# Weighted sum of the previous batch in one block, its normalising factors carried through DRAM

## The edit

The weighted sum of all eight heads of batch n-1 runs as one block in slot 2 of step n, with `probs_t` doubled to two batches. The reciprocals are written into the first 16 columns of a 128 by 128 tile, transposed by one TensorE transposition, moved by ScalarE into `zrow` (16 rows), stored to a DRAM tensor `zd` and read back with each row repeated for 32 partitions, straight into `zt`. GpSimd's repetition is gone. SyncE's order is a first quarter of the stacking, the sums out, the store, the sums back, the other three quarters, the load of x. On TensorE the graph aggregation moves from slot 1 to slot 0, ahead of the transposition of h1, and they change PSUM banks; on VectorE and ScalarE several pieces change slots, the statistics of x among them (slot 2 to slot 0). Semaphores not shown follow these moves.

```diff
-        zinv = sb("zinv", [P, C, H])
-        zrep = sb("zrep", [P, C, H, HD])
-        probs_t = sb("probs_t", [P, H, C, N])
+        zinv = sb("zinv", [P, P])
+        zrow = sb("zrow", [H * C, P])
+        zd = nc.dram_tensor("zd", [2, J, G * C * P], f32, kind="Internal").ap()
+        probs_t = sb("probs_t", [P, 2, H, C, N])
...
-            def stack(b):
+            def sums_out(b):
+
+                wait(sp, zrow_ready, b.count(1, 1))
+                wait(sp, zt_in, b.count(16, -16))
+                sp.dma_start(zd[b.slot(2), :, :].rearrange("j (e p) -> (j e) p", p=P),
+                             zrow[:, :]).then_inc(zd_out, 16)
+
+            def sums_back(b):
+
+                wait(sp, zd_out, b.count(16, 16))
+                wait(sp, attn_f, b.count(1, 0))
+                sp.dma_start(zt[:, :, :].rearrange("p g n -> p (g n)"),
+                             zd[b.slot(2), :, :].unsqueeze(1).broadcast_to([J, HD, G * C * P])).then_inc(zt_in, 16)
+
+            def stack(b, quads=range(J)):
 
                 p = b.slot(2)
...
-                for u in range(2):
-                    stack(Batch(u))
+                stack(Batch(0))
 
             def step(b, n):
+                if has(n, 1):
+                    stack(b.plus(1), range(0, 1))
+                if has(n, -1):
+                    sums_out(b.plus(-1))
                 if has(n, -2):
                     store(b.plus(-2))
+                if has(n, -1):
+                    sums_back(b.plus(-1))
+                if has(n, 1):
+                    stack(b.plus(1), range(1, J))
                 if has(n, 5):
 
                     nxt = b.plus(5)
@@ -269,8 +290,6 @@
                     if n is not None and n <= 2:
                         wait(sp, xb_ready, nxt.count(1, -3))
                     load_x(nxt)
-                if has(n, 2):
-                    stack(b.plus(2))
 
...
-            def replicate_sums(b):
-
-                wait(pool, zinv_ready, b.count(1, 1))
-                wait(pool, zt_mm, b.count(1, 0))
-                nc.gpsimd.tensor_tensor(
-                    zrep[:, :, :, :].rearrange("p c h d -> p (c h) d"),
-                    zinv[:, :, :].rearrange("p c h -> p (c h)").unsqueeze(2).broadcast_to([P, C * H, HD]),
-                    ones[:, :].unsqueeze(1).broadcast_to([P, C * H, HD]), ALU.mult).then_inc(zrep_ready, 1)
...
 
                 wait(dve, pt_mm, b.count(H, h + 1))
-                wait(dve, pv_mm, b.count(G, h // HG + 1 - G))
-                nc.vector.tensor_copy(probs_t[:, h, :, :], pt_ps[h % 2][:, :, :]).then_inc(pt_out[h % 2], 1)
+                wait(dve, pv_mm, b.count(1, -1))
+                nc.vector.tensor_copy(probs_t[:, b.slot(2), h, :, :], pt_ps[h % 2][:, :, :]).then_inc(pt_out[h % 2], 1)
 
             def invert_sums(b):
                 wait(dve, exp_ready, b.count(H, H))
-                wait(dve, zrep_ready, b.count(1, 0))
-                nc.vector.reciprocal(zinv[:, :, :],
-                                     zsum[:, b.slot(2), :, :].rearrange("p h c -> p c h")).then_inc(zinv_ready, 1)
+                wait(dve, zt_mm, b.count(1, 0))
+                nc.vector.reciprocal(
+                    zinv[:, 0:H * C].rearrange("p (j g c) -> p j g c", g=G, c=C),
+                    zsum[:, b.slot(2), :, :].rearrange("p (g j) c -> p j g c", g=G)).then_inc(zinv_ready, 1)
 
             def normalise(b):
 
-                wait(dve, zt_ready, b.count(1, 1))
-                wait(dve, pv_mm, b.count(G, G))
+                wait(dve, zt_in, b.count(16, 16))
+                wait(dve, pv_mm, b.count(1, 1))
                 wait(dve, attn_lo, b.count(1, 0))
                 nc.vector.tensor_tensor(attn[:, :, :], o_ps[:, :, :], zt[:, :, :], ALU.mult).then_inc(attn_f, 1)
 
@@ -571,25 +580,25 @@
                     if h in (2, 4) and has(n, 0):
                         move_probs(b, h - 1)
 
...
-                    if h == 4 and draining(n):
+                    if h == 5 and draining(n):
                         normalise(b.plus(-1))
                     find_min(b, n, h + 2)
+                    if h == 0 and has(n, 4):
+                        stats_x(b.plus(4))
                     if h == 0 and draining(n):
                         attention_residual(b.plus(-2))
+                    if h == 1 and has(n, 3):
+                        high_part(b.plus(3), yt_s, yt, yt_f, out0_mm, yt_hi)
                     if h == 1 and has(n, 2):
                         high_part(b.plus(2), h1t_s, h1t, h1t_f, v_mm, h1t_hi)
-                    if h == 2 and has(n, 3):
-                        high_part(b.plus(3), yt_s, yt, yt_f, out0_mm, yt_hi)
-                    if h == 2 and has(n, 4):
-                        stats_x(b.plus(4))
-                    if h == 4 and has(n, -1):
+                    if h == (5 if draining(n) else 4) and has(n, -1):
                         if not draining(n):
                             normalise(b.plus(-1))
                         if n == B:
                             split(b.plus(-1), attn_s, attn, attn_f, out1_mm, attn_hi, attn_lo)
                         else:
                             high_part(b.plus(-1), attn_s, attn, attn_f, out1_mm, attn_hi)
-                    if h == 5 and has(n, 2):
+                    if h == 4 and has(n, 2):
                         qk_high_part(b.plus(2), 0)
                     if h == 5 and has(n, 3):
                         graph_residual(b.plus(3))
@@ -598,11 +607,12 @@
                         move_probs(b, 6)
                     if h == 6 and has(n, 4):
                         high_part(b.plus(4), h0_s, h0, h0_f, yt_mm, h0_hi)
+                    if h == 7 and has(n, 0):
+                        move_probs(b, 7)
                     if h == 7 and has(n, 2):
                         qk_high_part(b.plus(2), 1)
                     if h == 7 and has(n, 0):
                         invert_sums(b)
-                        move_probs(b, 7)
...
+            def move_sums(b):
+
+                wait(act, zt_mm, b.count(1, 1))
+                wait(act, zd_out, b.count(16, 0))
+                nc.scalar.activation(zrow[:, :], d_ps[0][0:H * C, 0, 0:P], ACT.Copy).then_inc(zrow_ready, 1)
...
+                    if h == 5 and has(n, 0) and not draining(n):
+                        move_probs(b, 4)
+                    if h == 5 and has(n, 2):
+                        qk_move(b.plus(2), 0, bqs)
+                    exponentials(b, n, h + 1)
+                    if h == 5 and has(n, 0) and draining(n):
+                        move_probs(b, 4)
+                    if h == 3 and has(n, 0):
+                        move_probs(b, 2)
+                    if h == 1 and has(n, 3):
                         move_yt(b.plus(3))
-                    exponentials(b, n, h + 1)
-                    if h in (3, 5) and has(n, 0):
-                        move_probs(b, h - 1)
+                    if h == 1 and has(n, 2):
+                        move_h1t(b.plus(2))
+                    if h == 1 and has(n, -1):
+                        move_sums(b.plus(-1))
                     if h == 7 and has(n, 2):
                         move_v(b.plus(2))
                     if h == 0 and has(n, 0):
                         move_probs(b, 0)
-                    if h == 0 and has(n, 2):
-                        move_h1t(b.plus(2))
-                    if h == 3 and has(n, -1):
-                        move(b.plus(-1), zt[:, :, :], d_ps[0], zt_mm, attn_f, zt_ready)
-                    if h == 4 and has(n, 2):
-                        qk_move(b.plus(2), 0, bqs)
...
             def transpose_sums(b):
 
-                wait(pe, zrep_ready, b.count(1, 1))
+                wait(pe, zinv_ready, b.count(1, 1))
+                nc.tensor.transpose(d_ps[0][:, 0, 0:P], zinv[:, :], ident[:, :]).then_inc(zt_mm, 1)
+
+            def weighted(b):
+
+                wait(pe, v_ready, b.count(1, 1))
+                for half in range(2):
+                    wait(pe, pt_out[half], b.count(HG, HG))
+                wait(pe, attn_f, b.count(1, 0))
                 for g in range(G):
                     for c in range(C):
-                        last = nc.tensor.transpose(
-                            d_ps[0][:, g, P * c:P * (c + 1)],
-                            zrep[:, c, HG * g:HG * (g + 1), :].rearrange("p h d -> p (h d)"), ident[:, :])
-                last.then_inc(zt_mm, 1)
-
-            def weighted(b, g):
-
-                wait(pe, v_ready, b.count(1, 1))
-                for half in range(2):
-                    wait(pe, pt_out[half], b.count(HG, 2 * (g + 1)))
-                if g == 0:
-                    wait(pe, attn_f, b.count(1, 0))
-                for c in range(C):
-                    for j in range(HG):
-                        h = HG * g + j
-                        last = nc.tensor.matmul(o_ps[HD * j:HD * (j + 1), g, :],
-                                                v_sb[:, b.slot(4), c, HD * h:HD * (h + 1)],
```

(73 more changed lines are left out.)

## The computation

```python
h = relu(layernorm(x))
x = x + einsum('nm,bmd->bnd', adj, h) @ W0 + b0
h = relu(layernorm(x))
q, k, v = (h @ W + bias for each of Wq, Wk, Wv), in 8 heads
scores = q @ k.T / sqrt(32) + (1 - adj) * -1e9
attn = softmax(scores)
x = x + (attn @ v, heads side by side) @ Wo + bo
```

## Where the time went without the edit

| | before |
|---|---|
| three runs, us | 593.28, 593.5, 596.29 |
| median, us | 593.5 |
| profiled execution: its own time, us | 594.53 |
| its span in the trace, us | 591.9 |
| TensorE matmul busy, us (share) | 563.3 (95%) |
| VectorE busy, us (share) | 520.5 (88%) |
| ScalarE busy, us (share) | 495.8 (84%) |
| GpSimd busy, us (share) | 435.7 (74%) |
| packets of SyncE's queue, share of 16 DMA engines | 58.7% |
| TensorE's share of the chain that ended last | 90% |

### Its profile

One profiled execution on the slowest core, in us unless ns is written; L12 is line 12 of the kernel. 1 busy time (PEld: TensorE's weight loads), 2 busy tenths in 40 slices (PEclk: granted clock), 3 DMA queues, 4 the chain that ended last, 5 costly groups with the idle time before them and its releaser, 6 DMA issues.

```text
span 591.9 us, 17197 instructions
## 1 busy us (share of the span) xinstructions
PE 563.3 (95%) x5128; PEld 510.7 (86%) x5128; DVE 520.5 (88%) x1752; ACT 495.8 (84%) x1545; POOL 435.7 (74%) x544
## 2 busy tenths in 40 slices
PE   3778999999999999999999999999999999999985
PEld 3678899999999999999999999999999999998863
DVE  5788999998899999889999989999998999988884
ACT  4368988889898888989889898988889889887882
POOL 4765888787778878777888777788777778875311
PEclk9899999999999999999999999999999999999999
DMA  6057666556766556676655667665566766645660
GB/s 213 0 117 176 144 143 152 145 146 163 178 144 158 139 144 155 158 178 142 163 146 134 160 155 179 144 166 145 134 157 153 179 149 160 148 117 141 150 158 36
DMA packets 52971, 86.85 MB, mean 147 GB/s; under 512 B 10256, under 2 KB 11792, under 8 KB 52880
## 3 DMA queue, kind: packets, MB, share of 16 engines
q1 hardware_dynamic: 52736, 85.50, 58.7%
q10 hardware_dynamic: 144, 0.26, 0.1%
HBM read 10.23 MB, written 8.39 MB: 31 GB/s over the span
## 4 chain that ended last, share of the span: by engine, by line
PE 90%; DVE 4%; ACT 3%; issue 2%; DMA 1%; POOL 1%; DVEq 0%; ACTq 0%; POOLq 0%
PE d_ps L776 45%; PE pt_ps L842 18%; PE s_ps L830 12%; PE o_ps L866 10%; PE d_ps L851 2%; PE d_ps L802 2%; ACT probs L685 2%; DMA xt<-in_x_dram 1%; ACT h L642 0%; DVE s_ps L513 0%; DVE qk_s L464 0%; DVE h1t_s L450 0%; DVE attn L535 0%; POOL rs L306 0%; DVE st L470 0%
## 5 line engine op out<-in xcount | busy, mean ns | idle before, releaser
L685 ACT ACTIVATE probs<-s_ps,nmax 128x256 f32<-128x256 f32 x512 | 238.3, 474 | 44.0 <-DVE nmax L513 42.5
L513 DVE CUSTOM_DVE_ANT_0 s_ps<-s_ps,far 128x256 f32<-128x256 f32 x512 | 206.2, 447 | 33.8 <-PE s_ps L830 33.0
L842 PE MATMUL pt_ps<-ident,probs 128*128 128x128 f32 x1024 | 154.0, 273 | 6.9 <-ACT probs L685 5.0
L842 PEld LDWEIGHTS pt_ps<-ident,probs 128*128 128x128 f32 x1024 | 117.4, 140 | 10.6 <-ACT probs L685 9.7
L830 PE MATMUL s_ps<-qk_st 128*128 128x256 f32 x512 | 113.0, 302 | 0.4 <-ACT probs L685 0.4
L685 ACT ACTIVATION_READ_ACCUMULATOR probs<-s_ps,nmax 128x1 f32 x512 | 103.8, 203 | 0.0
L830 PEld LDWEIGHTS s_ps<-qk_st 128*128 128x128 f32 x512 | 78.2, 190 | 25.4 <-issue 24.9
L296 POOL TENSOR_TENSOR qk_s<-qk_f,qk_s 128x512 fp32r<-128x512 f32 x60 | 77.1, 1284 | 26.9 <-DVE qk_s L458 26.9
L522 DVE COPY probs_t<-pt_ps 128x512 f32<-128x512 f32 x128 | 85.5, 668 | 3.7 <-PE pt_ps L842 3.7
L695 ACT ACTIVATE probs_t<-pt_ps 128x512 f32<-128x512 f32 x128 | 77.5, 605 | 5.4 <-PE pt_ps L842 5.2
L513 DVE DVE_READ_ACCUMULATOR2_ANT nmax<- 128x1 f32 x512 | 70.9, 139 | 0.0
(11 more groups left out here) (76 smaller groups left out, 1049.2 us busy)
## 6 DMA issues: line engine op xcount, KB each, us to landing
qk_st<-qk_s SPq DMA_DIRECT2D x512, 128.0 KB, 2.4
xt<-in_x_dram SPq DMA_DIRECT2D x32, 256.0 KB, 3.3
out_dram<-x SPq DMA_DIRECT2D x32, 256.0 KB, 2.6
adj_nat<-in_adj_dram ACTq DMA_DIRECT2D x1, 256.0 KB, 3.8
w_in<-in_L_gnn_weight_dram SPq DMA_DIRECT2D x1, 256.0 KB, 3.9
w_in<-in_L_gnn_Wq_dram SPq DMA_DIRECT2D x1, 256.0 KB, 5.7
w_in<-in_L_gnn_Wk_dram SPq DMA_DIRECT2D x1, 256.0 KB, 6.7
w_in<-in_L_gnn_Wv_dram SPq DMA_DIRECT2D x1, 256.0 KB, 6.3
```

The costliest lines, as they stand in the source:

```text
L513: last = nc.vector.tensor_tensor_reduce(bank[:, c, :], bank[:, c, :], far[:, c, :], 1.0, BIG, ALU.add, ALU.min, nmax[:, b.slot(2), h, c:c ...
L685: last = nc.scalar.activation(probs[:, h % 4, c, :], s_ps[h % S_BANKS][:, c, :], ACT.Exp, bias=nmax[:, b.slot(2), h, c:c + 1], scale=-1.0, ...
L842: last = nc.tensor.transpose(pt_ps[h % 2][:, d, P * c:P * (c + 1)], probs[:, h % 4, c, P * d:P * (d + 1)], ident[:, :])
```

## Measured

Change in run time: +28.7%.

The changed kernel takes 764.8 us (median of four runs, 760.3 to 767.7) against 593.4 us: 1.287 times the time, 95% interval 1.279 to 1.295. It is 171 us slower, where 10 us less were forecast.

The account below looks back on a forecast made before the run. TensorE was taken to bound the steady steps, at about 17.2 us a batch. Saving 0.5 us a step gave 577.5 us; adding 2 us for the factors' return and 4 us for waits gave near 583.5 us, range 573 to 599.

Parts of the forecast that it names:

- the price of the round trip through DRAM: Factors' return after the last batch: two transfers of some 2.4 us each replace on-chip work, about 2 us once.
- The way to the other side: Late x or factors hold VectorE, delaying projection splits; TensorE waits 0.8 us each step: 603 us; slower by over 0.5%: 0.18.
- The saving on TensorE: Three transpositions go, about 0.35 us a step; one weighted-sum block saves 0.15 to 0.2; 16 us over 32 steps.
- The concern about SyncE: Load of x goes out later; VectorE waits up to 1 us, TensorE sees 0.1 to 0.2 us a step: 4 us.

Follow-up runs that it names:

- old factors: The changed kernel with `zt` doubled and VectorE multiplying with the factors of the batch before, the read back issued as it is: 623.4 us, ratio 1.047.

## Looking back

### Why the prediction was wrong

**The main cause.** The read that repeats the factors from DRAM over 128 partitions took 6.7 to 8.8 us in every step but the last two, median 7.8, and VectorE waited 145.9 us for it over the run. Writing the factors out four times over and reshaping this one read, so that its outermost size was 16 instead of 4, took the kernel from 764.8 to 621.5 us, 143 of the 171 us lost; cutting it into four reads of 32 partitions each took it to 615.9 us (one run). With nothing behind it in the queue, after the last batch, a read of the old shape kept the DMA engines busy at a share of 0.21, about 3.4 of 16, with at most 5 packets under way at one time, and took 5.9 us. A read of the new shape in that place took 3.3 us, at a share of 0.76 while its data moved and with up to 19 packets under way.

That the outermost size sets the number of engines fits every run, but no trace here names the engines one by one. The Trainium skill states it, in "DMA: Bandwidth & Descriptors", "Rules for kernel authors": an outermost dimension smaller than 16, such as a leading broadcast of a few copies, confines the whole transfer to at most that many engines. By that rule the read ran on at most 4 engines; the share of 0.21, the packets under way and the 143 us agree.

**How 8 us became 5.3 us a step, and why TensorE got slower.** The 27 steady steps took 22.5 us each against 17.2 before, 142 us in all; the drain behind them took 31 us longer. VectorE runs in order. While it stands before the multiplication with the factors, the residual of the graph layer behind it does not run, and the v projection waits for its PSUM bank: 106.9 us over the run. After such a wait, one of 6.27 us, TensorE came back at a granted clock of 0.52 (nearly all at 1.2 GHz), and twelve matmuls took 2.93 us instead of 1.68. In one step of 23.8 us, 4.4 us of waiting and about 2.7 us of slow matmuls (four groups after the wait against their usual times) stand against 0.5 us saved.

**The step of the prediction that failed** is the price of the round trip through DRAM, in size and in place. The prediction took two transfers of "some 2.4 us each by the page's times to landing". That time belonged to 128 KB transfers whose source and destination have 32 partitions outermost. The store of the sums did take about 1.9 us (median); the read, with 256 KB and an outermost size of 4, took 7.8 us, more than three times 2.4. The prediction also charged the round trip once, at about 2 us after the last batch. It stands in every step: VectorE comes to the multiplication 6.1 us after the transposition that starts the round trip. The store goes out 0.6 us after that transposition, so by this arithmetic two transfers of 2.4 us would have fitted, with 0.7 us to spare; with 1.9 and 7.8 us the factors come 4.2 us too late, and VectorE waited 4.6 us a step on average.

**The way to the other side was named, and too small.** The prediction put a late load of x or late factors at 0.8 us a step and 603 us. It was the factors, at 5.3 us a steady step.

**The saving on TensorE was right:** the prediction summed 0.5 us a step, and the shortest steady steps measured, in a kernel that multiplies with the factors of the batch before, took 16.7 us against 17.2. The changed kernel never received it. With the read reshaped, VectorE still waited 28.6 us for the factors, and with the factors of the batch before used instead, 45.1 us for x; each alone ends near 622 us, and only both together reach 592.3 us. No version that multiplies with the batch's own factors came below the kernel before (594 us); the best took 615.9 us.

**The concern about SyncE was right.** Its longer program pushes the load of x out to where VectorE asks for it earlier. With the factors out of the way that cost 45.1 us of waiting, though mainly because the slow read delayed the load: it landed after 5.7 us, and after 2.9 us with the reshaped read, where 10.2 us of waiting for x were left.

**What stays open.** With the reshaped read and the factors of the batch before together, the 27 steady steps took 459.8 us against 465.1 before, 17.0 us each, but the time is only 1.7 us lower. From the start of the last graph aggregation to the end of the span the trace shows 69.5 us against 64.5 before, so the drain gives back 5 us. Which part of the new order does that was not tried.

### What to carry to other kernels

Price a transfer by its shape, not by its bytes alone: look at its outermost dimension before anything waits for it. Here sizes of 16 and 32 did well, and 4 did not. A round trip through memory that replaces on-chip work has to fit between its producer and its consumer in every step, with the issuing queue's own program counted in; a few microseconds of transfer in the middle of an in-order engine's program stop all that stands behind it. When two waits hide behind each other, taking away one shows only part of what it costs.

### What the runs showed of the hardware

- A 256 KB broadcast read took 3.6 us with 16 as its outermost size and 7.8 us with 4 (medians), with the same transfers behind it. With nothing behind it the first took 3.3 us and the second 4.8 to 5.9 us.
- A slow read delays what follows in the same queue: the load of x took 5.7 us to land (median) behind the read of the old shape with old factors, 2.9 us behind the reshaped one.
- An 8 KB store to DRAM took 1.9 us to land (median), hardly less than the 2.1 us of the 256 KB store of the output beside it.
- TensorE's matmul busy time rose from 563 to 613 us with 96 fewer records. After a wait of 6.27 us the next 6 us ran at a granted clock of 0.52, and the twelve matmuls there, as those after a wait of 4.37 us, took 2.93 us instead of 1.68.
